# Each output tile of a feed-forward layer in two parts of three products, in neighbouring gaps between scores

**Trace summary.** The page is one execution under the profiler, slowest core; times in us unless marked ns, Lnnn a source line. Parts: engine busy times, 40 slices in busy tenths (PEclk is TensorE's granted clock), DMA queues, the critical chain, the costliest instruction groups (busy, mean ns, idle before and its releaser), DMA issues. The chain is left out here.

```text
span 3478.4 us, 71261 instructions
## 1 busy us (share of the span) xinstructions
PE 3251.8 (93%) x21856; PEld 2183.5 (63%) x21856; DVE 2432.6 (70%) x6582; ACT 1778.3 (51%) x3404; POOL 535.9 (15%) x1081
## 2 busy tenths in 40 slices
PE   4999999999999999999999999389999999999998
PEld 3777777777777777777777777034454455445455
DVE  4666666666666666666666665478878878878874
ACT  3444444543543543444444443066666666666664
POOL 1001101101101100100100110222222222222220
PEclk9999999999999999999999999599999999999999
DMA  3000000000000000000000000222222222222220
GB/s 125 8 7 7 13 7 7 13 7 7 13 7 7 13 7 7 13 7 7 13 7 7 12 5 4 55 74 73 71 75 73 70 76 70 72 74 68 73 63 18
DMA packets 128553, 115.89 MB, mean 33 GB/s; under 512 B 14464, under 2 KB 114080, under 8 KB 128384
## 3 DMA queue, kind: packets, MB, share of 16 engines
q1 hardware_dynamic: 128512, 115.39, 12.0%
HBM read 67.26 MB, written 48.07 MB: 33 GB/s over the span
## 5 line engine op out<-in xcount | busy, mean ns | idle before, releaser
L1720 DVE TENSOR_REDUCE negmax<-ps 128x1 f32<-128x384 f32 x1152 | 583.1, 548 | 123.7 <-PE ps L1402 120.1
L634 PE MATMUL ps<-wdown,hid 128*128 128x192 f32 x3456 | 637.2, 327 | 0.0
L634 PEld LDWEIGHTS ps<-wdown,hid 128*128 128x128 f32 x3456 | 570.6, 190 | 24.8
L774 ACT ACTIVATE silu<-ps 128x384 f32<-128x384 f32 x576 | 283.1, 492 | 572.0 <-PE ps L279 564.2
L1036 DVE TENSOR_TENSOR gu<-ps,silu 128x384 f32<-128x384 f32 x576 | 317.4, 556 | 255.0 <-ACT silu L774 207.6
L279 PE MATMUL ps<-ffn_xa_hi,wa_hi 128*128 128x384 f16 x1344 | 440.9, 328 | 2.3 <-DVE ffn_xb L1772 1.5
L279 PE MATMUL ps<-ffn_xb,wb_hi 128*128 128x384 f16 x1344 | 438.7, 326 | 0.0
L279 PE MATMUL ps<-ffn_xa_lo,wa_hi 128*128 128x384 f16 x1344 | 438.7, 326 | 0.0
L279 PE MATMUL ps<-ffn_xa_hi,wa_lo 128*128 128x384 f16 x1344 | 438.7, 326 | 0.0
L279 PE MATMUL ps<-ffn_xb,wb_lo 128*128 128x384 f16 x1344 | 438.6, 326 | 0.0
L1044 DVE TENSOR_TENSOR hid<-gu,gates 128x384 f32<-128x384 f32 x576 | 311.3, 549 | 2.2 <-PE ps L634 1.2
(11 more groups left out here) (293 smaller groups left out, 6056.0 us busy)
## 6 DMA issues: line engine op xcount, KB each, us to landing
h<-h_scratch SPq DMA_DIRECT2D x64, 288.0 KB, 2.8
h_scratch<-h SPq DMA_DIRECT2D x32, 288.0 KB, 2.2
parts_scratch<-decay SPq DMA_DIRECT2D x96, 96.0 KB, 1.7
parts_scratch<-qk_min SPq DMA_DIRECT2D x192, 48.0 KB, 2.0
parts_scratch<-forget SPq DMA_DIRECT2D x96, 96.0 KB, 1.7
stacks<-parts_scratch SPq DMA_DIRECT2D x64, 144.0 KB, 3.4
gu<-parts_scratch SPq DMA_DIRECT2D x64, 144.0 KB, 3.4
out<-ho SPq DMA_DIRECT2D x32, 288.0 KB, 2.3
```

The costliest lines, as they stand in the source:

```text
L634: last = nc.tensor.matmul(D3[:, t, 0:D], hid[:, j % 3, cols(t)], wdown0[:, j, :], start=j == 0 and t != 1, stop=j == HT0 - 1, skip_group_c ...
L774: nc.scalar.activation(silu[:, i % 2, :], G[i % 2][:, 0:N], ACT.Silu).then_inc(silu_ready.sem, 1)
L1720: nc.vector.tensor_reduce(negmax[:, s % NT, h % 2, h // 2:h // 2 + 1], S[n % 2], AX.X, ALU.max, negate=True).then_inc(max_ready.sem, 1)
```

**Old kernel.**

| what | value |
|---|---|
| time, median of 3 runs | 3482.77 us (3481.33 to 3483.56) |
| the profiled execution's own time | 3480.18 us |
| its span in the profile | 3478.4 us |
| TensorE matmul busy, share of the span | 93% |
| VectorE busy | 70% |
| ScalarE busy | 51% |
| second layer alone, 2500 to 3300 us: TensorE, VectorE, ScalarE busy | 773.62, 651.93, 538.46 of 800 us |
| granted TensorE clock there | 1.00 of full speed |

**Computes.**

```python
def _L1_attn_ref(x, ...):                     # 12 heads of 16
    xq = fake_quant_sym8(x)                   # one scale for all of x
    logits = einsum('bhnd,bhmd->bhnm', Q, K)
    attn = integer_approx_softmax(logits)     # row maximum subtracted, exp2 made linear
    return einsum('bhnm,bhmd->bhnd', attn, V) ... @ Wo + bo

def _L1_ffn_ref(x, in_weight, in_bias, out_weight):   # 192 -> 768 -> 192
    h = gelu(einsum('td,hd->th', xt, in_weight) + in_bias, approximate=False)
    return einsum('th,ho->to', h, out_weight)

h = h + _L1_attn_ref(_layernorm(h), ...)
h = h + _L1_ffn_ref(_layernorm(h), ...)
```

**Modification.**

`ffn_out` gets a part `c` and makes three of the six products of a tile; only the second part signals `out_done`. The second part of each of the three tiles is put one gap later than the first, the additions on VectorE one gap later too, and the transposes of the normalised batch f with the split of their high part on ScalarE go from the gap of k = 1 to that of k = 3 in round 5.

```diff
-                def ffn_out(e, t, q):
-                    for j in range(HT1):
+                def ffn_out(e, t, q, c):
+                    for j in range(3 * c, 3 * c + 3):
                         last = nc.tensor.matmul(Q[q][:, 0:D], act6[j][:, cols(t)], wout1[:, j, :],
                                                 start=j == 0, stop=j == HT1 - 1)
-                    last.then_inc(out_done.sem, 1)
+                    if c == 1:
+                        last.then_inc(out_done.sem, 1)
 # TensorE, k == 3 and s == 1
-                                    ffn_out(e, 0, q0)
+                                    ffn_out(e, 0, q0, 0)
-                            if k == 1 and s == 2 and attn:
+                            if k == 1 and s == 2:
...
                                     maxima_rows(b, 1, q1)
+                                if e is not None:
+                                    ffn_out(e, 0, q0, 1)
 # TensorE, k == 3 and s == 3, and on
-                                ffn_out(e, 1, q0)
-                            if k == 1 and s == 4 and nxt:
...
+                                ffn_out(e, 1, q0, 0)
+                            if k == 1 and s == 4:
+                                if e is not None:
+                                    ffn_out(e, 1, q0, 1)
+                                if nxt:
...
+                                    values(b + 1, 1 - par_, 0, 2, q1)
                             if k == 3 and s == 4:
                                 if e is not None:
                                     pe.wait_ge(ho_ready.sem, ho_ready.nth(e, 2))
-                                    ffn_out(e, 2, q0)
+                                    ffn_out(e, 2, q0, 0)
...
-                            if k == 1 and s == 5 and f is not None:
+                            if k == 1 and s == 5 and e is not None:
+                                ffn_out(e, 2, q0, 1)
+                            if k == 3 and s == 5 and f is not None:
                                 if e is not None:
                                     pe.wait_ge(ho_ready.sem, ho_ready.nth(e, 3))
...
 # ScalarE
-                            if k == 1 and s == 5 and f is not None:
+                            if k == 3 and s == 5 and f is not None:
                                 split_high(f, q0)
 # VectorE
-                            if k == 3 and s == 1 and e is not None:
+                            if k == 1 and s == 2 and e is not None:
                                 add_ffn(e, par_, 0, q0)
...
+                            if k == 1 and s == 4:
                                 if e is not None:
                                     add_ffn(e, par_, 1, q0)
-                            if k == 1 and s == 4:
                                 if attn:
                                     context(b, 0, first)
...
-                                if e is not None:
-                                    add_ffn(e, par_, 2, q0)
                                 if nxt:
                                     scale_values(b + 1, 1 - par_, 1, q1)
+                            if k == 1 and s == 5 and e is not None:
+                                add_ffn(e, par_, 2, q0)
```

More of the change, by code:

```diff
@@ L1506, in step @@
                                 if e is not None:
-                                    ffn_out(e, 0, q0)
-                            if k == 1 and s == 2 and attn:
-                                if n2:
-                                    pe.wait_ge(full_ready.sem, full_ready.nth(b + 2, 3))
-                                maxima_rows(b, 1, q1)
+                                    ffn_out(e, 0, q0, 0)
+                            if k == 1 and s == 2:
+                                if attn:
+                                    if n2:
+                                        pe.wait_ge(full_ready.sem, full_ready.nth(b + 2, 3))
+                                    maxima_rows(b, 1, q1)
+                                if e is not None:
+                                    ffn_out(e, 0, q0, 1)
                             if k == 3 and s == 2 and f is not None:
@@ L1525, in step @@
                                     pe.wait_ge(ho_ready.sem, ho_ready.nth(e, 1))
-                                ffn_out(e, 1, q0)
-                            if k == 1 and s == 4 and nxt:
-                                if f is not None:
-                                    pe.wait_ge(h4_ready.sem, h4_ready.nth(f, 2))
-                                values(b + 1, 1 - par_, 0, 2, q1)
+                                ffn_out(e, 1, q0, 0)
[3 more added lines that the diff above has]
+                                if nxt:
+                                    if f is not None:
+                                        pe.wait_ge(h4_ready.sem, h4_ready.nth(f, 2))
+                                    values(b + 1, 1 - par_, 0, 2, q1)
                             if k == 3 and s == 4:
```

**Effect.** Slower: a run takes 1.4% more time than it did.

| what | before | after |
|---|---|---|
| time, median (measured side by side) | 3482.05 us | 3529.66 us |
| ratio, with its 95% interval | | 1.0136 (1.0119 to 1.0154) |
| span of the profiled execution | 3478.4 us | 3528.4 us |
| second layer, 2500 to 3300 us: row maxima made by VectorE | 769 | 736 |
| length of a step, from the count (800 us x 36 / maxima) | 37.45 us | 39.13 us |

The change costs 47.6 us. The count of maxima makes a step 1.68 us longer, but it is a count over a window that doesn't end with a step; by the starts (2632.09 to 2782.11 us before, 2645.88 to 2802.28 after) it is 1.60 us, and 30 such steps are 48 us. The score products of the pipeline begin at 2237 us in both profiles; the last one starts at 3377.5 us before and at 3422.8 after, 45.3 us later. So the loss is in the second layer.

The account below looks back on a forecast made before the run. No one engine sets the pace: each gap lasts as long as its busiest engine needs. About 1.0 us lost in about 30 full steps made 3482.8 + 30 = 3513; predicted 3512 us, between 3476 and 3535.

Parts of the forecast that it names:

- this step: Second tile: first half's gap can't shorten, TensorE idles about 1.0 us, and the moved half comes back in the next gap.
- The first tile was called neutral: First output tile: its long gap gives 1.0 us to its neighbour, which has little spare, so the move is neutral.
- The third tile was let to cost nothing: Step's last part: transposes one gap later, chain shorter, next layer's first product at about 2732.3, 1.0 us late.
- the later start of the transposes: Step's last part: transposes move from 2727.76 to about 2729.7, behind late maxima and the addition.
- the shortening of the chain behind them: Transposes to next layer's first product: 3.56 us shortens to about 2.6 us, with one score gap left inside.
- VectorE's wait of 0.7 us: Gap after the second tile's first half: VectorE's addition waits for the second half, idling some 0.7 us with work queued.
- Nothing behind it gives that back: After the next layer's first product: its 1.0 us delay is not recovered by anything later.
- The way to a faster kernel: After long gaps: sooner score pairs end starving, later transposes hide, each step gains 0.5 us, 3468 us; chance of faster 0.17.

**Why the prediction was right in direction and low in size.**

**The main cause.** The kernel went from 3482.05 to 3529.66 us, and the forecast was 3512. The main cause is a half tile taken out of a gap where TensorE's time was free and put into one where it is not. The last score product in the gap from which the second tile gives up a half waits for row maxima that VectorE makes only after the normalisation statistics. It comes 2.38 us after the tile's start in the change and before, and 2.37 us with three of the six products left out. The half then makes the next gap 1.07 us longer. Split alone, this tile cost 27.0 of the 47.6 us. With the same three products left out instead of moved, the time fell by 1.3 us only, which isn't clear of zero. The forecast had this step right, and its size: 1.0 us a step, where 0.95 was measured at the feed-forward layer's first product.

In this gap one waiting product holds up another that could run. In the profile of the change ScalarE had read both buffers of the transposed scores by 2736.86 + 1.05 = 2737.91, but the second of them was filled only from 2739.01, behind the score product that waited for its maxima until 2738.84:

```profile
2736.86 1.05 ACT L1621 ACTIVATE wa_hi<-ps,cst 128x384 int32<-128x384 f32 x2 [1.26 <-PE ps L1424]
...
2739.01 0.32 PE L1424 MATMUL ps<-stacks 64*128 64x384 f16 x1
```

The Trainium skill, page "TensorE: Matmul & The Clock Gate", section "Step-by-step: what each phase is for", says that matmuls stay in program order and only weight loads are pulled ahead; with that rule the trace agrees.

**The first tile was called neutral: wrong, about 0.3 us a step.** The forecast let its long gap give its neighbour 1.0 us one to one. The gap gives 0.97 and the neighbour grows by 1.16, and the output projection then waits for the later addition, 0.17 us more. Split alone, this tile cost 9.4 us, about half of the 18 us by which the forecast fell short.

**The third tile was let to cost nothing: wrong, and as large.** The forecast put the later start of the transposes at about 1.9 us and the shortening of the chain behind them (high parts, low parts, the feed-forward layer's first product) at 1.0. What was left, 1.0 us, is what the second tile alone costs, so the third tile's split added nothing. Split alone, with the transposes moved, it cost 12.3 us. The chain did shorten, from 3.56 to 2.42 us, more than forecast. But the transposes start 1.47 us later, behind maxima, the second half and its addition, as VectorE's maxima let the shortened gap pass on only 0.41 us of what it saves. In the whole change they start 2.29 us late, and the first product comes 1.16 us late against the forecast's 1.0: two errors, 0.35 and 0.17 us, in part cancel.

**VectorE's wait of 0.7 us: there, and nearly without a price.** It measured 0.74 us. With the order inside the gap altered so that it vanished, the whole change cost 44.0 us instead of 47.6 (0.17 us less a step in the traces), and the kernel with the second tile alone 34.0 instead of 27.0, since TensorE now waited for the later addition. The forecast's sum did not add this wait to the 1.0 us, and rightly; the text gave it more weight than it has.

**"Nothing behind it gives that back": right, and the next gap adds 0.16 us.** The second block of the feed-forward layer's products comes 15.02 us behind the second tile's start instead of 13.70, since VectorE's quantisation and maxima follow the low parts in its order.

The sum, for the step shown: 1.16 + 0.16 + 0.35 = 1.67 us. In the other kind of step it is 1.11 + 0.16 + 0.25 = 1.52, and the mean of the two is the 1.60 us by which a step grew, against the 1.0 forecast. The three tiles split one at a time cost 9.4 + 27.0 + 12.3 = 48.7 us, and all together 47.6: they hardly act on each other, and none of them gains. So the later transposes alone (a loss only in the third tile's 12.3 us) and an equal price for each broken-up tile (16 us each) don't explain the outcome. The way to a faster kernel, that earlier score pairs would feed ScalarE and VectorE better, did not happen: ScalarE's idle time before its weights grows (before `wb_hi`, `wa_hi` and `wa_lo` 65.9, 61.4 and 49.3 us in 800 became 75.8, 63.8 and 69.4).

What stays open: the two halves of the first tile take 1.07 and 1.17 us from their start to the next score product, 0.19 us more than the whole tile's 2.05, and no run shows what that surplus is made of.

**What to carry to other kernels.**

In a pipeline of engines with fixed orders, moving work from a long gap to a short one can help only if the long gap is as long as that engine's own work; look for what its last instruction waits for, and take the work away as a test before moving it. Here that test says "free" where the move costs 27 us. Even where the long gap does shrink, as with the first tile here, the neighbour can grow by more. A result that is completed one gap later also moves everything that needs it or its bank, and the wait lands on whoever comes next in order, however little the engines are busy on average.

**What the runs showed of the hardware.**

From its start to the next products, a tile of six float32 products with 192 columns took 2.05 us (first and third tile) or 2.15 us (second tile). Its two halves in the change took 2.24 to 2.26 us together, 1.07 to 1.18 us each. So breaking a tile up took TensorE 0.11 to 0.21 us more, with no wait on another engine shown inside the halves; what follows a half is not always what followed the whole, so this isn't the price of the break alone.
